# One Trainium2 core, a two-layer cross-attention and FFN network: the end of the attention and the last FFN written as one program in one drawn-up order

## The chip, the cores and the metric

The kernel runs on one core of one Trainium2 chip. The metric is the time of one execution on the device in microseconds (us), the median of several runs; less is better. TensorE is called PE here, VectorE DVE, ScalarE ACT, GpSimd POOL, and SyncE SP, as in the profile.

## The reference

The input x has 8 batches of 256 rows of 256 numbers, in float32. Four residual steps follow, each on the layer norm of x:

```python
x = x + _L0_xattn_ref(_layernorm(x), ctx_2048, mask_BxS2_bk0)       # masked softmax over 64 context rows
x = x + _L0_ffn_ref(_layernorm(x), up, up_b, down, down_b)          # MXFP4 weights, gelu, 256 -> 1024 -> 256
x = x + _L1_xattn_ref(_layernorm(x), ctx_2048, wq, ..., k_norm_w)   # 16 heads of 128, 4 key heads, 64 + 256 keys
x = x + _L1_ffn_ref(_layernorm(x), w_fc, w_proj)                    # 256 -> 1024 -> 256, int5 weights
```

The third step has RMS norm and rotary positions on queries and keys, a causal softmax over the rows themselves and 64 context rows, and an output product with wo. The last one quantises its two weight matrices in the kernel. For each block of 64 weights it tries 16 scales and keeps the one with the least square error, then rounds with it:

```python
for s in np.linspace(0.4, 1.0, 16):
    scale = base * s
    deq = clip(round(wb / scale), -15, 15) * scale
    err = sum((deq - wb) ** 2)
    ...                               # keep the scale of the least err
deq = clip(round(wb / best_scale), -15, 15) * best_scale
h = maximum(x @ (w_fc + (deq_fc - w_fc)).T, 0);  y = (h * h) @ (w_proj + (deq_proj - w_proj)).T
```

## The kernel before, in words

Products that need float32 quality are made of three bfloat16 or float16 products: each operand is split in a high part and a rest (names with hi and lo), and PE adds hi*hi, hi*lo and lo*hi in one PSUM bank. The high part is a copy by ACT, the rest a subtraction by DVE, which reads the high part: so a product's result goes PE, ACT, DVE, PE. PSUM is read by ACT and DVE alone.

There are three blocks, one after the other, each with its own program for the five engines and a point between them where all engines meet.

- `block_ab` (to L1701): the first attention and first FFN for all batches, and the first half of the scale search. All engines' work stands there in an order written out by hand, call by call.
- `block_c` (L1709 to L2225): the second attention. It is one software pipeline of steps. STEPS is 64: 8 batches by 8 pairs of heads. Its loop runs over s from FIRST = -8 to LAST = 67, and in each pass every engine does a fixed list of work for several stages at once: in pass s, PE projects keys and values of unit s+7 and queries of unit s+8, turns the queries of unit s+6, makes the scores of pair s+4, the probabilities times values of pair s+1, and the output product of pair s-1. `within` drops a call whose number is outside 0 to 63, so the passes -8 to -1 fill the pipeline (called the prologue below) and the last eleven drain it. A head's chain is: score (PE, L1850), maxima (DVE, L2122), biases (POOL, L2065), exps (ACT, L1947), inverses (DVE, L2131), highs (ACT, L1960), rests (DVE, L2140), a transposing DMA on SP's queue (L2209), values (PE, L1871 to L1879), values (ACT L1970, DVE L2158), finish (PE, L1897), and after eight pairs `add` to X (DVE, L2152).
- The second half of the search lies in block_c too: 64 units of 512 weights by one scale. Unit n has find_round (ACT, L98), find_distance (DVE, L105), find_square (ACT, L112) and find_total (DVE, L118). The loop gives unit s to pass s, so that unit 0 is in pass 0 and unit 63 in pass 63. After the loop DVE chooses the scale (`choose`, L128 to L132, five operations over 128x1024 or to 128x64).
- SP's queue holds, in each pass, move(s-1, 0), move_k(s+3) and move(s-1, 1): transposing DMAs of probabilities and keys. In pass 60 `weights()` stands between move_k and move: it waits until q_out and kv_out are full (all projections made, since the raw weights land in xT_hi and xT_lo) and loads w_fc and w_proj with two DMAs of 1 MB (L2200).
- `block_d` (L2228 to L2546): the last FFN. NCH = 8 chunks of 128x512 weights are dequantised: on DVE a product with the inverse step (L2451), two roundings (L2452, L2453) and a product with the step (L2455); on POOL the difference to the raw weight (L2430) and the sum (L2432); PE turns it (L2317), ACT and DVE split it (L2380, L2462). MADE is the order of the chunks. The rows are taken in NGR = 4 groups of 512 rows (two batches). A group has a layer norm (L2467 to L2477, the last on DVE, the root on POOL), its transposes (L2351), and for k from 0 to 7 an up product of 6 matmuls with 512 columns (L2328), relu, square, split (L2399, L2404 or L2491, L2409, L2496), and a down product of 12 matmuls with 256 columns (L2341). `add` adds the group's result to X (L2503), and SP stores it. Up results have two PSUM banks (p_h), the split squares two slots; the two halves of the transposed rows have a bank each.

Of the kernel before, what the change touches and what calls it, by code (L numbers as in the profile page):

```python
# [17 lines left out]
P = 128  # L18
# [116 lines left out]
def block_ab(nc, dr, sb):  # L135

    with ExitStack() as ctx:
# [52 lines left out]
        def quarter(i):  # L190
# [35 lines left out]
        piece_hi, piece_out, piece_lo, minus_set, turn_out, ctxT_out = (sem(x) for x in (  # L226
            "piece_hi", "piece_out", "piece_lo", "minus_set", "turn_out", "ctxT_out"))
# [13 lines left out]
        up_out, gelu_done, gelu_out, gelu_hi, down_out, ffn_added, bias_added = (sem(x) for x in (  # L241
            "up_out", "gelu_done", "gelu_out", "gelu_hi", "down_out", "ffn_added", "bias_added"))
# [101 lines left out]
        def _(pe):  # L344
# [73 lines left out]
            def gelu_rest(b, j):  # L418
                pe.wait_ge(gelu_hi, 4 * b + j + 1)
                pe.wait_ge(minus_set, 1)  # L420
                nc.tensor.matmul(p_h[j % 2][:], minus[:], gT_hi[:, 2 * j:2 * j + 2, :], start=False, stop=True,
                                 skip_group_check=True).then_inc(gelu_out, 1)

# [67 lines left out]

            def turn_rest(b):
                pe.wait_ge(turn_hi[0], b + 1)
                pe.wait_ge(minus_set, 1)
                nc.tensor.matmul(p_t[b % 2][:], minus[:], aT_hi[:, b % 2], start=False, stop=True,
                                 skip_group_check=True).then_inc(turn_out, 1)

            def ctx_rest_t(h):
                pe.wait_ge(ctxT_hi_done, h + 1)
                pe.wait_ge(minus_set, 1)  # L500
                nc.tensor.matmul(p_t[h][:].rearrange("p h s -> p (h s)"), minus[:], sb["ctxT_hi"][:, h], start=False,
                                 stop=True, skip_group_check=True).then_inc(ctxT_out, 1)
# [183 lines left out]
        def _(act):  # L686
# [57 lines left out]
            def turn_low(b):  # L744
                act.wait_ge(turn_out, b + 1)
                nc.scalar.copy(aT_lo[:, b % 2], p_t[b % 2][:]).then_inc(turn_lo[0], 1)

            def ctx_low(h):
                act.wait_ge(ctxT_out, h + 1)
                nc.scalar.copy(sb["ctxT_lo"][:, h], p_t[h][:].rearrange("p h s -> p (h s)")).then_inc(ctxT_lo_done, 1)  # L750

# [29 lines left out]

            def gelu_low(b, j):
                act.wait_ge(gelu_out, 2 * b + j // 2 + 1)
                nc.scalar.copy(gT_lo[:, 2 * j:2 * j + 2, :], p_h[j % 2][:]).then_inc(gelu_lo[j % 2], 1)
# [924 lines left out]
def block_c(nc, dr, sb):  # L1709


    with ExitStack() as ctx:
# [6 lines left out]
        def bank(name, shape):  # L1719
# [35 lines left out]
        p_kv = bank("p_kv", [P, 2, HD])  # L1755
# [12 lines left out]
        ld_raw, vc_set, vc_ready = sem("ld_raw"), sem("vc_set"), sem("vc_ready")  # L1768
        search_link, mean_done, root_done, k_turned, k_normed = (sem(x) for x in (
            "c_search_link", "mean_done", "root_done", "k_turned", "k_normed"))  # L1770
# [6 lines left out]
        FIRST, LAST = -8, STEPS + 3  # L1777
# [11 lines left out]
        def unit(g, B, t):  # L1789
            return 2 * (NG * B + g) + t  # L1790
# [5 lines left out]
        def _(pe):  # L1796
# [19 lines left out]
            @within  # L1816
            def project_kv(m):
                g, B, t = unit_of(m)
                part(pe, kv_act, m)
                part(pe, kv_dve, m)  # L1820
                w = [sb[k][:, :, g * 2 * HD:(g + 1) * 2 * HD] for k in ("wkv_hi", "wkv_lo")]
                three(p_kv[:].rearrange("p a d -> p (a d)"), xT(B, t), w).then_inc(kv_out, 1)
# [11 lines left out]
            def score(p, i):  # L1834
# [3 lines left out]
                pe.wait_ge(xq_lo, unit(g, b, 1) + 1)  # L1838
# [63 lines left out]
            for s in range(FIRST, LAST):  # L1902
# [6 lines left out]
                score(s + 4, 1)  # L1909

        @block.scalar
        def _(act):
# [67 lines left out]
            for s in range(FIRST, LAST):  # L1980
# [656 lines left out]
```

## Time and profile before

| | |
|---|---|
| median of 3 runs | 900.82 us (899.53 to 904.87) |
| the profiled execution | 903.7 us |
| its span, first to last instruction | 901.5 us |
| PE busy in it | 730.7 us (81%) |
| DVE busy | 790.3 us (88%) |
| ACT busy | 716.2 us (79%) |
| POOL busy | 433.2 us (48%) |
| granted TensorE clock, mean | 0.912 |
| first work of block_c on PE, DVE's last of it, first of block_d | 256.8, 769.9, 770.4 us |

The profile comes from one execution. Its times are microseconds from the first instruction. In the rows by stretch, each row is a stretch of time with its length, then for PE, PE's weight loads (PEld), DVE, ACT and POOL the busy time with the number of instructions in brackets, then the granted TensorE clock (1.00 is 2.4 GHz, 0.5 is 1.2 GHz), the mean busy share of the 16 DMA engines and the GB/s moved. A timeline row has the start, the duration, engine, line, operation, what it writes and reads, and in square brackets the idle time before it with what ended it. Durations of neighbours overlap, since an instruction starts before the one ahead has left the engine: what an instruction costs its engine is the distance between starts.

### The profile page before, as it was taken

The numbers are of one execution on the slowest core, as the hardware profiler recorded it, in microseconds if no ns is written. First come the engines' busy times: TensorE is split into PE (matmuls) and PEld (weight loads), VectorE is DVE, ScalarE is ACT, GpSimd is POOL, SyncE is SP. The second block draws the span as 40 slices with busy tenths as digits, with TensorE's granted clock in tenths as the row PEclk, the third lists the DMA queues.
The fourth block names the chain that finished last, engine by engine and source line by source line (L and its number), as shares of the span: only waits on it lengthen the run. The fifth ranks groups of instructions, "written<-read, shape, count | busy, mean of one in ns | idle before, by whom it ended". The sixth has DMA issues, their size and how long they took to land. (4 is left out here: it accounts for less than half of the span.)

```text
span 901.5 us, 19517 instructions
## 1 busy us (share of the span) xinstructions
PE 730.7 (81%) x5980; PEld 522.0 (58%) x5980; DVE 790.3 (88%) x1826; ACT 716.2 (79%) x2233; POOL 433.2 (48%) x855
## 2 busy tenths in 40 slices
PE   2774796589537899999999999999999866357997
PEld 2432574445314677777777777777777645235665
DVE  4799889888976899999999999999999958977664
ACT  2562799999936999999999999999999966234442
POOL 5632550264417666666666666666666610452000
PEclk9595896999758999999999999999999979579999
DMA  9412000011040554544544545444444572000001
GB/s 253 153 47 94 1 1 1 1 41 55 0 93 19 81 86 80 81 84 82 84 88 81 90 81 81 81 81 80 83 81 83 87 160 55 0 1 14 12 24 48
DMA packets 171206, 59.67 MB, mean 66 GB/s; under 512 B 155488, under 2 KB 169056, under 8 KB 170848
## 3 DMA queue, kind: packets, MB, share of 16 engines
q1 hardware_dynamic: 168176, 55.68, 31.4%
q10 hardware_dynamic: 2928, 2.75, 1.1%
q8 instruction: 49, 0.80, 0.4%
q14 instruction: 53, 0.43, 0.2%
HBM read 16.46 MB, written 2.10 MB: 21 GB/s over the span
## 5 line engine op out<-in xcount | busy, mean ns | idle before, releaser
L1947 ACT ACTIVATE c_p_s<-c_p_s,c_nbias,c_qrms 128x192 f32<-128x192 f32 (+1 forms) x256 | 213.4, 1121 | 0.5 <-POOL c_nbias L2065 0.5
L1947 ACT ACTIVATION_READ_ACCUMULATOR c_p_s<-c_p_s,c_nbias,c_qrms 128x1 f32 x256 | 171.0, 786 | 0.0
L1960 ACT ACTIVATE c_parts<-c_p_s,c_rinv 128x192 bf16<-128x192 f32 (+1 forms) x256 | 164.7, 1051 | 6.5 <-DMA c_pT<-c_parts 6.4
L112 ACT ACTIVATE off<-off,back 128x512 f32<-128x512 f32 x128 | 131.1, 1046 | 1.7 <-DVE off L105 1.6
L98 ACT ACTIVATE near<-mag,fifteen 128x512 uint8<-128x512 f32 x128 | 130.6, 1043 | 0.0
L1919 ACT ACTIVATE c_junk<-c_p_q 128x128 bf16<-128x128 f32 x256 | 105.1, 870 | 21.0 <-PE c_p_q L1801 21.0
L2140 DVE SCALAR_TENSOR_TENSOR c_parts<-c_p_s,c_rinv,c_parts 128x192 bf16<-128x192 f32 (+1 forms) x256 | 110.7, 474 | 6.8 <-ACT c_parts L1960 6.8
L2122 DVE TENSOR_REDUCE c_smax<-c_p_s 128x1 f32<-128x192 f32 (+1 forms) x256 | 95.1, 411 | 8.2 <-PE c_p_s L1850 8.2
L1850 PE MATMUL c_p_s<-c_kT,c_qT_hi 128*128 128x128 bf16 (+1 forms) x512 | 101.0, 248 | 0.0
L2065 POOL TENSOR_TENSOR c_nbias<-c_smax,c_qrms 128x2 f32<-128x2 f32 x128 | 25.2, 197 | 157.7 <-DVE c_smax L2122 157.7
L1919 ACT ACTIVATION_READ_ACCUMULATOR c_junk<-c_p_q 128x1 f32 x256 | 99.1, 798 | 0.0
L105 DVE SCALAR_TENSOR_TENSOR off<-mag,near 128x512 f32<-128x512 f32 x128 | 87.2, 691 | 2.8 <-ACT near L98 2.7
L118 DVE TENSOR_REDUCE err<-off 128x8 f32<-128x512 f32 x128 | 84.5, 670 | 3.6 <-ACT off L112 3.5
L2000 POOL TENSOR_TENSOR c_rot<-c_rc,c_rs 128x512 f32<-128x512 f32 x64 | 81.2, 1269 | 3.8 <-DVE c_rs L2089 3.8
L1970 ACT CAST vf_hi<-c_p_o 128x512 bf16<-128x512 f32 x64 | 74.9, 1170 | 5.5 <-PE c_p_o L1879 5.5
L2017 POOL TENSOR_TENSOR c_rms<-c_mean,neghalf 128x5 f32<-128x5 f32 x64 | 75.7, 1183 | 0.1
L1938 ACT CAST c_qT_hi<-c_p_xq 128x512 bf16<-128x512 f32 x64 | 74.5, 1164 | 1.0 <-PE c_p_xq L1830 1.0
L1897 PE MATMUL c_p_y<-wo_hi,vf_hi 128*128 128x256 bf16 x256 | 69.8, 273 | 0.1
L1897 PE MATMUL c_p_y<-wo_hi,vf_lo 128*128 128x256 bf16 x256 | 69.8, 273 | 0.0
L1897 PE MATMUL c_p_y<-wo_lo,vf_hi 128*128 128x256 bf16 x256 | 69.8, 273 | 0.0
L1848 PE MATMUL c_p_s<-kcT_hi,c_qT_hi 128*128 128x64 bf16 x256 | 49.6, 194 | 18.9 <-DVE c_parts L2140 11.6
L1850 PE MATMUL c_p_s<-c_kT,c_qT_lo 128*128 128x128 bf16 (+1 forms) x256 | 63.6, 248 | 0.0
(257 smaller groups left out, 2814.1 us busy)
## 6 DMA issues: line engine op xcount, KB each, us to landing
X<-in_x ACTq DMA_DIRECT2D x4, 512.0 KB, 11.5
a_stage_f<-in_wq SPq DMA_DIRECT2D x1, 2048.0 KB, 7.5
a_stage_f<-in_wo SPq DMA_DIRECT2D x1, 2048.0 KB, 8.4
c_pT<-c_parts SPq DMA_TRANSPOSE x128, 3.3
out<-X SPq DMA_DIRECT2D x8, 256.0 KB, 2.5
a_stage_f<-in_up SPq DMA_DIRECT2D x2, 512.0 KB, 8.9
a_stage_f<-in_down SPq DMA_DIRECT2D x2, 512.0 KB, 12.7
mag<-in_w_fc SPq DMA_DIRECT2D x1, 1024.0 KB, 15.1
```

What stands on the lines that cost most here:

```text
L98: self.nc.scalar.activation(self.near(n), self.mag(u), ACT.Relu, bias=self.sb["fifteen"][:, 0:1], scale=-float(INVERSES[self.first + b])). ...
L105: self.nc.vector.scalar_tensor_tensor(self.off(n), self.mag(u), -float(INVERSES[self.first + b]), self.near(n), ALU.mult, ALU.subtract).th ...
L112: self.nc.scalar.activation(self.off(n), self.off(n), ACT.Square, bias=self.sb["back"][:, x:x + 1], scale=float(SHRINKS[x])).then_inc(self ...
L118: self.nc.vector.tensor_reduce(self.sb["err"][:, self.first + b, u * self.CB:(u + 1) * self.CB], self.off(n).rearrange("p (a b) -> p a b", ...
L1850: last = nc.tensor.matmul(own, q[x], k[y], start=False, stop=m == 2, skip_group_check=True)
L1897: last = nc.tensor.matmul(p_y[:, t, :], o[x], w[y], start=j == 0 and i == 0 and t == 0 and n == 0, stop=h == NH - 1 and n == 2, skip_group ...
L1919: last = nc.scalar.activation(junk[:, r], p_q[:, r, :], ACT.Square, accum_out=ssq[:, t, r:r + 1])
L1947: last = nc.scalar.activation(s, s, ACT.Exp, bias=nbias[:, n % 4, t:t + 1], scale=qrms[:, 2 * j + i, t:t + 1], accum_out=rsum[:, n % 4, t: ...
L1960: last = nc.scalar.activation(parts[:, j % 2, i, at], p_s[n % 3][:, at], ACT.Copy, scale=rinv[:, n % 4, t:t + 1])
L2000: nc.gpsimd.tensor_tensor(rot[:, t, 0:REP], rc[:, 0:REP], rs[:, 0:REP], ALU.add).then_inc(q_rotated, 1)
L2122: last = nc.vector.tensor_reduce(smax[:, n % 4, t:t + 1], p_s[n % 3][:, OFF[t]:OFF[t] + ROW[t]], AX, ALU.max, negate=True)
L2140: last = nc.vector.scalar_tensor_tensor(parts[:, j % 2, i, ALL + OFF[t]:ALL + OFF[t] + ROW[t]], p_s[n % 3][:, at], rinv[:, n % 4, t:t + 1] ...
```

## The change

block_c and block_d become one block, `block_cd`.

- The loop runs only to CUT = 50 (passes -8 to 49). From there on each engine but SP has a written-out list of calls, in which the rest of the attention, the rest of the search, the choice of the scales, the dequantisation and the whole last FFN are mixed. In DVE's list the first is stat(0), the last add_ffn(3).
- The search is moved ahead by EARLY = 8 units: find_round(s + 8) and so on, so that unit 0 is in pass -8, unit 57 in pass 49, and units 58 to 63 stand at the head of the lists.
- SP's loop is kept as it was over all passes, but the two 1 MB loads become eight of 256 KB, one after each of the probability moves' first and second halves in passes 60 to 63; each pair of pieces has its own semaphore, which deq_unit waits for.
- The two roundings of the dequantisation go from DVE to POOL, and so does the last step of the layer norm (`normed`). (DVE functions of these names stand in the text but are not called.) `choose` is cut in its five operations, with other work between them.
- The FFN's tensors lie in space that attention's tensors leave: its weights in wq_hi and wq_lo, the dequantisation in mag, off and err, xn in wkv_hi, the squares in qT_hi and qT_lo. Each first use waits for the last reader. Up results now take turns in three banks (attention's score banks), the split squares have four slots, and the transposed rows one bank in place of two.
- Some functions of block_ab that nothing calls are taken out.

```diff
-def block_c(nc, dr, sb):
+def block_cd(nc, dr, sb, out):
...
-        FIRST, LAST = -8, STEPS + 3
+        FIRST, CUT = -8, 50
+        EARLY, LOADED = 8, STEPS - 4
...
+            def w_turn(q):
+                pe.wait_ge(wq_done, 2 * q + 2)
...
+            def up(i, k):
+                n = FK * i + k
+                if k == 0:
+                    pe.wait_ge(z_lo, DH * (i + 1))
+                if i == 0:
+                    pe.wait_ge(w_lo, MADE.index(k // 2) + 1)
+                if n < 3:
+                    pe.wait_ge(rest_done, 2 * STEPS - 2 + n)
+                part(pe, rect_done, n - 2)
...
-            for s in range(FIRST, LAST):
+            for s in range(FIRST, CUT):
...
+            project_kv(57)
+            turn_q(56)
+            finish(49)
+            project_q(58)
+            score(54, 0)
...
+            values(61)
+            up(0, 0)
+            w_turn(2)
+            finish(61)
+            up(0, 1)
+            values(62)
+            up(0, 2)
+            up(0, 3)
+            values(63)
+            w_turn(3)
+            finish(62)
+            finish(63)
+            w_turn(4)
+            down(0, 0)
...
+            up(1, 3)
+            w_turn(7)
+            up(1, 4)
+            down(0, 4)
...
         @block.scalar
...
-                find_round(s)
+                find_round(s + EARLY)
...
-                find_square(s)
+                find_square(s + EARLY)
...
         @block.gpsimd
...
+            def deq_round(q):
+                pool.wait_ge(deq_in, q + 1)
+                part(pool, deq_done, q - 1)
+                nc.gpsimd.tensor_scalar(tick[:, q % 2], unit[:, q % 2], MAGIC, MAGIC - QMAX, ALU.add, ALU.max
+                                        ).then_inc(deq_near, 1)
+                pool.wait_ge(deq_near, 2 * q + 1)
+                nc.gpsimd.tensor_scalar(whole[:, q % 2], tick[:, q % 2], MAGIC + QMAX, -MAGIC, ALU.min, ALU.add
+                                        ).then_inc(deq_near, 1)
...
+            deq_round(0)
+            deq_round(1)
+            w_change(0)
+            biases(61, 1)
+            w_change(1)
...
+            w_change(5)
+            deviation(1)
+            normed(1)
+            deq_round(6)
+            w_change(6)
+            deq_round(7)
+            w_change(7)
...
         @block.vector
...
-                find_total(s - 1)
+                find_total(s - 1 + EARLY)
...
-                find_distance(s)
+                find_distance(s + EARLY)
...
-            find.choose(dve, Link(dve, search_link))
+            stat(0)
+            rope_q(57)
...
+            choose_first()
+            choose_step()
+            turn_q(62)
+            maxima(60, 0)
+            maxima(60, 1)
+            maxima(61, 0)
+            deq_unit(0)
...
+            deq_unit(4)
+            rests(63, 1)
+            w_low(2)
...
         @block.sync
...
-            for s in range(FIRST, LAST):
+            for s in range(FIRST, STEPS + 3):
                 move(s - 1, 0)
                 move_k(s + 3)
-                if s + 3 == STEPS - 1:
-                    weights()
+                if 0 <= s - LOADED < NCH // 2:
+                    load(2 * (s - LOADED))
                 move(s - 1, 1)
-            sp.wait_ge(ld_raw, 32)
+                if 0 <= s - LOADED < NCH // 2:
+                    load(2 * (s - LOADED) + 1)
```

## Rows read from the trace of the kernel before

**Rows 1.** The kernel's stretches, columns as explained above.
```profile
90.00:240.00 150.00, 116.07 (x723) 76.51 (x722) 131.89 (x267) 140.88 (x309) 63.88 (x110) 0.88 0.05 15
...
256.80:299.30 42.50, 29.87 (x192) 18.14 (x193) 28.69 (x61) 22.93 (x107) 24.95 (x48) 0.79 0.36 69
299.30:671.50 372.20, 358.34 (x3459) 272.42 (x3458) 370.29 (x973) 370.57 (x1377) 236.54 (x510) 1.00 0.49 83
...
720.10:761.50 41.40, 30.26 (x270) 22.85 (x270) 28.00 (x65) 28.52 (x72) 3.04 (x12) 0.88 0.57 123
761.50:782.95 21.45, 2.85 (x14) 2.46 (x14) 20.29 (x33) 2.29 (x4) 5.82 (x6) 0.61 0.00 0
782.95:819.70 36.75, 23.84 (x127) 14.30 (x128) 30.97 (x51) 16.61 (x29) 20.25 (x15) 0.81 0.00 1
819.70:896.90 77.20, 71.60 (x502) 48.86 (x502) 45.93 (x85) 33.36 (x56) 3.11 (x4) 1.00 0.06 21
```

**Rows 2.** Timeline of DVE, one pass in the middle of block_c.
```profile
708.17 0.68 DVE L2084 TENSOR_TENSOR c_rc<-c_p_q,cosw 128x512 f32<-128x512 f32 x1
...
710.02 0.74 DVE L2122 TENSOR_REDUCE c_smax<-c_p_s 128x1 f32<-128x192 f32 x2
...
710.79 0.67 DVE L118 TENSOR_REDUCE err<-off 128x8 f32<-128x512 f32 x1
711.44 0.88 DVE L2140 SCALAR_TENSOR_TENSOR c_parts<-c_p_s,c_rinv,c_parts 128x192 bf16<-128x192 f32 x2
712.23 0.68 DVE L2113 TENSOR_TENSOR c_qT_lo<-c_p_xq,c_qT_hi 128x512 bf16<-128x512 f32 x1
...
713.61 0.68 DVE L105 SCALAR_TENSOR_TENSOR off<-mag,near 128x512 f32<-128x512 f32 x1
714.21 0.75 DVE L2122 TENSOR_REDUCE c_smax<-c_p_s 128x1 f32<-128x192 f32 x2
714.88 0.68 DVE L2158 TENSOR_TENSOR vf_lo<-c_p_o,vf_hi 128x512 bf16<-128x512 f32 x1
715.48 0.68 DVE L2084 TENSOR_TENSOR c_rc<-c_p_q,cosw 128x512 f32<-128x512 f32 x1
```

**Rows 3.** Timeline of ACT, the longest stop in attention's end.
```profile
737.27 0.84 ACT L1960 ACTIVATE c_parts<-c_p_s,c_rinv 128x192 bf16<-128x192 f32 x2 [6.40 <-DMA c_pT<-c_parts]
```

**Rows 4.** DMA issues: count, KB each, median us from issue to landing.
```profile
c_pT<-c_parts SPq DMA_TRANSPOSE x128, 3.3
...
xT_lo<-in_w_proj SPq DMA_DIRECT2D x1, 1024.0 KB, 9.2
```

**Rows 5.** The chain that ended last: start, us, what.
```profile
838.88 0.87 PE d_p_t L2351 x8
...
868.77 1.29 PE d_p_h L2328 x6
870.06 1.31 PE d_p_y L2341 x12
...
896.87 0.69 DVE X L2503
```

**Rows 6.** Timeline of DVE, the choice of scales and block_d's start.
```profile
762.88 1.86 DVE L128 TENSOR_REDUCE best<-err 128x64 f32<-128x1024 f32 x1
...
770.43 1.41 DVE L2467 BATCH_NORM_STATS2 d_stats<-X 128x6 f32<-128x256 f32 x4 [0.54 <-PEq L1712]
...
792.91 1.37 DVE L2452 TENSOR_SCALAR d_tick<-d_unit 128x512 f32<-128x512 f32 x1
794.32 0.43 DVE L2453 TENSOR_SCALAR d_near<-d_tick 128x512 f32<-128x512 f32 x1
```

**Rows 7.** Groups of POOL's instructions, whole span: busy us, mean ns | idle before.
```profile
L2430 POOL TENSOR_TENSOR d_moved<-d_deq,xT_lo 128x512 f32<-128x512 f32 x4 | 6.2, 1561 | 8.4 <-DVE d_deq L2455 8.4
L2432 POOL TENSOR_TENSOR d_wq<-xT_lo,d_moved 128x512 f32<-128x512 f32 x4 | 5.8, 1448 | 0.3
...
L1139 POOL TENSOR_SCALAR drop<-keep 128x512 f32<-128x512 f32 x1 | 0.6, 619 | 0.1
```

More of the change, by code:

```diff
@@ L1911, in _ @@
+            down(3, 6)
+            down(3, 7)
         @block.scalar
@@ new lines, in _ @@
+            maxima(54, 1)
+            values(51)
+            inverses(54, 0)
+            turn_q(57)
+            maxima(55, 0)
+            inverses(54, 1)
+            rope_k(58)
+            rests(54, 0)
+            rests(54, 1)
+            inverses(55, 0)
+            find_total(57)
+            rope_q(59)
+            maxima(55, 1)
+            rope_k(59)
+            rests(55, 0)
+            values(52)
+            maxima(56, 0)
+            inverses(55, 1)
+            maxima(56, 1)
@@ new lines, in _ @@
+            rope_q(62)
+            rope_k(63)
+            choose_far()
+            maxima(59, 0)
+            inverses(58, 1)
+            values(56)
+            turn_q(60)
+            maxima(59, 1)
+            choose_shrink()
+            inverses(59, 0)
+            values(57)
+            rests(58, 1)
+            rests(59, 0)
+            inverses(59, 1)
+            add(55)
+            turn_q(61)
+            rests(59, 1)
+            rope_q(63)
+            choose_first()
+            choose_step()
@@ new lines, in _ @@
+            turn_q(62)
+            maxima(60, 0)
+            maxima(60, 1)
+            maxima(61, 0)
+            deq_unit(0)
+            values(58)
+            turn_q(63)
+            inverses(60, 0)
+            inverses(60, 1)
+            deq_unit(1)
+            deq_scale(0)
+            rests(60, 0)
+            rests(60, 1)
+            values(59)
+            z_low(0, 0)
+            maxima(61, 1)
+            inverses(61, 0)
+            deq_scale(1)
+            rests(61, 0)
+            z_low(0, 1)
@@ new lines, in _ @@
+            inverses(61, 1)
+            maxima(62, 0)
+            maxima(62, 1)
+            w_low(0)
+            rests(61, 1)
+            inverses(62, 0)
+            deq_unit(2)
+            values(60)
+            rests(62, 0)
+            maxima(63, 0)
+            inverses(62, 1)
+            deq_scale(2)
+            w_low(1)
+            maxima(63, 1)
+            inverses(63, 0)
+            rests(62, 1)
+            deq_unit(3)
+            values(61)
+            rests(63, 0)
+            inverses(63, 1)
@@ L2600, in program @@
             block_ab(nc, dr, sb)
-        block_c(nc, dr, sb)
-        search.close()
-        block_d(nc, sb, out)
+        block_cd(nc, dr, sb, out)
 _OUT = (NB, S, D)
```

1316 lines of the change are left out of this document (1007 added, 309 removed).

## Prediction

> **What bounds the kernel now.** I read the busy shares by stretch first, then the timelines of DVE and ACT in one pass of block_c and at its end, then the chain that ended last, and last the groups of POOL. The busy shares split the span in three kinds [rows 1]. In the long middle (299.3 to 671.5) DVE and ACT are busy 370 of 372 us and PE 358: nothing in the change takes work from that stretch, so it stays. The reader is to see in the last four rows how it differs afterwards. While attention drains (720.1 to 761.5) DVE and ACT work 28 of 41.4 us. Then PE has 2.85 us of work in 21.45: it waits for the choice of the scales and the first weights, which DVE makes alone. Up to 819.7 PE still has only 24 of 36.75 us, at a granted clock of 0.81; the weights come at the pace of DVE's and POOL's dequantisation. Only from 819.7 on is PE the bound, 71.6 of 77.2 us at clock 1.00. So between 720 and 820 some 100 us hold 57 us of PE's work, and it is these holes the change can fill. One stop inside attention's end is the DMA queue's: ACT waits 6.40 us for a transposed probability tile [rows 3], just when the two 1 MB loads are on the way (the second takes 9.2 us to land, a transpose 3.3) [rows 4].
>
> **Part 1, the search ahead by eight units.** Each pass of the prologue gets one unit more: on DVE 0.60 for the distance and 0.65 for the total [rows 2], on ACT about as much. From 256.8 to 299.3 DVE is busy 28.7 and ACT 22.9 of 42.5 us [rows 1], so most fits in idle time. Not all: DVE's two operations stand in front of work that PE waits for, and ACT has hardly a gap in the last prologue passes. Lower bound 0, upper bound 8 x 1.25 = 10 us. I take 3.5: the early passes wait long for PE and swallow it (I count 0.6 there), the last three are nearly full and give some 1 us each. The middle is the same work shifted by eight units. On the original clock pass 50 begins on DVE at 671.5 (714.88 is the start of pass 56 [rows 2], six passes of 7.2 to 7.3 us earlier). With the change it begins at 671.5 + 3.5 = 675.0.
>
> **Part 2, DVE from the cut to the last rests.** This is the first leg of the path, since the order of DVE's list is fuller than PE's and ACT's there: up to the last rests, rests(63, 1), I count for the attention 7 ropes of queries and keys at 1.85 (708.17 to 710.02), 20 maxima with their inverses at 0.77, 22 rests at 0.79, 8 turned queries and 12 values at 0.60, 7 totals at 0.65, 6 distances at 0.60, one add at 0.6 [rows 2]: 13.0 + 15.4 + 17.4 + 12.0 + 4.6 + 3.6 + 0.6 = 66.6 us. New in between: the choice of the scales, 7.0 us (762.88 to 770.43 less 0.54 idle), the norm's statistics 1.7 (1.41 for the four rows [rows 6] and about 0.3 for their joining), step and inverse about 0.8, five deq_unit and four deq_scale at some 0.65, four rests of turned weights and rows at 0.60 (each an operation of 128x512 like those of [rows 2]): 7.0 + 1.7 + 0.8 + 5.9 + 2.4 = 17.8. Together 84.4 us. The roundings are not in it: POOL has them now. What idle time comes on top no row shows. Nearest is block_ab, also an order written out call by call: DVE is busy 131.9 of 150 us there [rows 1], which for 84.4 us of work would be 11.5 us idle. Below, it can be 0, as in the loop's middle. I take 6, between, since this list has more independent work beside each chain than the drain had, but each engine's list is strict: whatever waits holds back all behind it. So rests(63, 1) is done at 675.0 + 84.4 + 6.0 = 765.4.
>
> **Part 3, the loads.** The two 1 MB loads become eight of 256 KB, two per pass. SP issues them between transposes, and a transpose behind one waits for 256 KB, not for 2 MB: by the 9.2 us for the end of 2 MB [rows 4] about 1.2 us each. The single stop of 6.40 us [rows 3] goes; spread over a list with other work in it I count the eight small ones in the 6 us above. At the worst the whole 6.4 comes back (a rival below), at best nothing. The first pair is issued after moves of pair 59, whose rests stand 6.5 us ahead of deq_unit(0) in DVE's list: enough for 2.4 us of transfer. Behind rests(63, 1) no piece is left but the last pair ahead of its move; its transpose takes 3.3 [rows 4]: values(63) on PE starts at 768.7.
>
> **Part 4, PE from there to the end.** From values(63) on, PE's list holds 28 up products at 1.29 and 32 down products at 1.31 [rows 5], values and two finishes (by columns 15 and 2 x 12 of the down product's twelfths: 1.6 + 2.6), and 11 groups of four transposes at 0.44 (0.87 for eight [rows 5]) = 36.1 + 41.9 + 4.2 + 4.8 = 87.0 us. The first four up products already lie inside attention's end, where PE has room. Old losses per group of rows (each group's first down product waits for the add of the last one) show as 77.2 us for 71.6 of work [rows 1]; at that rate 6.8 us would be lost here. Three banks and four slots let up products run ahead while the add is made, and the list puts two of them there: I take 3.5, half; lower bound 0. The add, store and end take 901.5 - 896.87 = 4.6 us as before [rows 5]. Sum: 768.7 + 87.0 + 3.5 + 4.6 = 863.8 us span.
>
> **Part 5, does PE wait for weights?** The last chunk is needed at down(0, 4), which stands 24.5 us behind values(63) in the list: 793. POOL starts on chunk 0 after deq_unit(0), 62 us of DVE work behind the cut: 675 + 62 + 6 = 743. It does per chunk two roundings and two tensor operations. A rounding of 128x512 is not in the trace on POOL; the nearest row is a tensor_scalar of that size at 0.62, and at the other end stands a two-tensor operation at 1.56 [rows 7]. I take 0.62: same kind and size. A chunk is then 2 x 0.62 + 1.56 + 1.45 = 4.25 us, eight 34; one layer norm and the small ones between add 4, waits for DVE (chunk 2's unit stands 10 us behind chunk 1's) some 6. That ends at 787, and with turning and splitting 2 us more at 789: 4 us before PE needs it. At 1.56 per rounding it would be 15 us later, and PE late by 11.
>
> **The frame.** The profiled execution took 903.7 us for a span of 901.5, 2.2 more; the median of the runs, 900.82, is 0.3% below it. 863.8 + 2.2 = 866.0, less 0.3% = 863.3; rounded, 864 us, a gain of 4.1%. Cover lost elsewhere costs nothing: the point where all engines met between the blocks (0.54 us [rows 6]) and the 17 us in which PE and ACT stood still go, and what is late next is DVE's list, then PE's.
>
> **Rivals.**
> A. The order holds with no idle time: 6 and half of 3.5 us less, prologue at 1 instead of 3.5: 854. For it speaks the middle's 370 of 372; against it block_ab's 88% [rows 1].
> B. The pieces hold transposes as the big load did: 6.4 us [rows 3] come back: 870. Against it: each is an eighth, and a load has other work ahead of it.
> C. POOL sets the pace of the weights. DVE's rounding took 1.37 us at 792.91, when POOL was at work, and 0.43 at 794.32 [rows 6]: the two hold each other up, by as much as 0.9 us for an operation. In the new list DVE has deq_unit, deq_scale, squares and rests of 128x512, all reading two tensors from SBUF, beside POOL's 32 operations. If every one of these is held by 0.45 on average, 14 us; less the 4 of margin, 10 more: 874. The Trainium skill ("SBUF — State Buffer", Who interferes with whom) says this outright: the port pair that the two share is locked for a whole instruction, also when DVE reads two SBUF operands and POOL reads SBUF, and the loser waits to its end. The pair of rows agrees in kind. Against the full effect: POOL's means in block_d, 1.56 and 1.45 [rows 7], were taken beside a DVE that was busy 31 of 37 us [rows 1], so part of it is in the sum already.
> D. Slower than before: PE runs the FFN at its lower clock. From 761.5 to 782.95 the granted clock was 0.61, after PE had stood still, and 0.81 up to 819.7 with PE busy 65% [rows 1]. All 87 us at 1.2 GHz would cost 87 more. It takes 37 of the 87 us at the low level to lose the gain, from there on slower; all of it gives 951. Against it: in the 94 us from the cut to values(63) PE's list has 76 us of work, 81%, and after that it is nearly full. The old drain, 73% full (30.26 of 41.4), had 0.88, the middle, 96% full, 1.00 [rows 1]; no row stands between, and a clock of 0.88 in that leg would still leave PE behind DVE's list.
>
> **How the numbers follow.** The forecast has 0.54, A 0.12, B 0.11, C 0.18, D 0.05. The range: below, A's end with the bounds of the prologue and PE's losses, 864 - 6 - 3.5 - 3.5 = 851, a little more for counting errors in 84 us, 848; above, C and the upper bounds of idle time (5.5) and prologue (6.5) in part: 882. A measurement of this kernel can tell about 1% from no change; of D 0.03 lies over it and 0.02 within it, the rest is faster by more than 1%: 0.95, 0.02, 0.03.
>
> **What would show it.** Pass 50 on DVE some 3.5 us later than 671.5, with no idle time on DVE in the prologue's last passes: part 1. No wait over 3 us of any engine for a transposed tile: part 3; rests(63, 1) near 765 with DVE idle about 6 us from the cut: part 2. PE at clock 1.00 throughout, waiting less than 4 us for weights from then on, and 87 us of its work in about 90: parts 4 and 5. POOL's roundings near 0.62 us. Wrong it would be if DVE idles over 12 us in that leg, if PE waits for wq_done chunk by chunk (C), or if the clock falls after the cut (D).

## The result, and the profile after

The changed kernel takes 889.3 us (median, 888.7 to 892.7), the one before 900.2 beside it: a ratio of 0.9876, 95% interval 0.9834 to 0.9918. The sign was as forecast, the gain 1.2% where I had 4.1%. The span of the profiled execution is 886.9 us, its mean granted clock 0.922. Two executions of the experiments below, one of e_round_dve (974.3 us) and one of e_norm_add (926.7 us), ran at a granted clock of 0.81 and 0.82 and are not in their ratios.

The stretches after, cut at the points of my sum: from the first statistics on DVE to the end of the last rests, from there to PE's last wait for the norm, and to the first of the last two adds. The next three rows are 20 us each.

```profile
core 0: us, PE busy (x) PEld busy (x) DVE busy (x) ACT busy (x) POOL busy (x), PEclk, DMA share, GB/s
671.30:767.80 96.50, 76.25 (x705) 57.09 (x706) 84.49 (x205) 73.95 (x243) 70.56 (x101) 0.98 0.48 94
767.80:829.00 61.20, 43.72 (x259) 27.56 (x259) 33.14 (x63) 21.62 (x39) 50.95 (x36) 0.89 0.05 14
829.00:882.30 53.30, 53.23 (x386) 37.83 (x386) 30.74 (x48) 23.08 (x40) 0.00 (x0) 1.00 0.06 21
...
740.00:760.00 20.00, 13.15 (x140) 10.22 (x137) 15.28 (x37) 11.45 (x33) 16.92 (x15) 1.00 0.66 132
760.00:780.00 20.00, 12.41 (x80) 7.75 (x80) 10.91 (x17) 10.75 (x23) 18.54 (x12) 0.98 0.27 54
780.00:800.00 20.00, 15.81 (x99) 10.87 (x100) 11.19 (x22) 7.46 (x13) 16.15 (x13) 0.85 0.00 0
```

The hole of the old profile, in which PE had 2.85 us of work in 21.45 [rows 1], is gone. No engine waits 6 us for a transposed tile any more [rows 3]: the longest such wait from 690 us on is 0.3 us. But between 740 and 800 the fullest engine is now POOL, with 51.6 of 60 us, while DVE, PE and ACT all wait. What POOL does there is seen in its groups from 700 to 840 (busy us, mean ns | idle before), which answer to [rows 7]:

```profile
L2526 POOL TENSOR_SCALAR wkv_hi<-X,c_d_mv,c_d_rstd 128x256 f32<-128x256 f32 x16 | 21.9, 1380 | 0.3
L2533 POOL TENSOR_SCALAR mag<-mag 128x512 f32<-128x512 f32 x8 | 17.1, 2139 | 2.4 <-DVE mag L3049 1.9
L2536 POOL TENSOR_SCALAR mag<-mag 128x512 f32<-128x512 f32 x8 | 15.4, 1930 | 0.7
...
L2541 POOL TENSOR_TENSOR off<-mag,xT_lo 128x512 f32<-128x512 f32 x4 | 5.4, 1360 | 3.1 <-DVE mag L3064 3.1
L2544 POOL TENSOR_TENSOR err<-xT_lo,off 128x512 f32<-128x512 f32 x4 | 5.4, 1347 | 0.3
```

The roundings (L2533, L2536) take 2.14 and 1.93 us, not 0.62, and a row of the norm (L2526) takes 1.38. The roundings are slower than an operation with two tensors (L2541, L2544). The starts bear the durations out: 771.93 and 773.94 in the chain below are 2.01 us apart. Who waits for them is seen in DVE's timeline (in brackets the idle time and what ended it):

```profile
757.70 0.69 DVE L3064 TENSOR_TENSOR mag<-mag,near 128x512 f32<-128x512 f32 x1 [1.95 <-POOL mag L2536]
765.74 0.69 DVE L3064 TENSOR_TENSOR mag<-mag,near 128x512 f32<-128x512 f32 x1 [2.62 <-POOL mag L2536]
773.89 0.69 DVE L3064 TENSOR_TENSOR mag<-mag,near 128x512 f32<-128x512 f32 x1 [2.64 <-POOL mag L2536]
778.42 1.74 DVE L3064 TENSOR_TENSOR mag<-mag,near 128x512 f32<-128x512 f32 x1 [3.83 <-POOL mag L2536]
```

Each of these four is deq_scale, the product with the step. The last two stand in DVE's list ahead of the values of pair 63, whose high part ACT had ready at 773.4: attention's own last results wait behind the weights, and PE begins to finish that pair only at 781.42, after 6.90 us idle. The chain that ended last (start, us, what) shows the same from the other end:

```profile
763.78 1.93 POOL mag L2536
...
769.59 2.25 POOL mag L2533
771.93 1.93 POOL mag L2536
773.94 2.44 POOL mag L2533
776.46 1.94 POOL mag L2536
778.42 1.74 DVE mag L3064
...
810.82 6.17 POOL wkv_hi L2526 x4
```

### The profile page after: what moved, and what is told of

It is laid out like the page before. It is cut to its first block and busy times, and to the rows that moved or that the text cites. A ratio compares the mean times of both kernels' runs of the same rounds, so it can differ in the third digit from the quotient of the medians.

```text
span 886.9 us, 19482 instructions
## 1 busy us (share of the span) xinstructions
PE 723.6 (82%) x5915; PEld 519.3 (59%) x5980; DVE 776.1 (88%) x1794; ACT 715.0 (81%) x2233; POOL 496.6 (56%) x887
## 5 line engine op out<-in xcount | busy, mean ns | idle before, releaser
L2188 ACT ACTIVATE c_p_s<-c_p_s,c_nbias,c_qrms 128x192 f32<-128x192 f32 (+1 forms) x256 | 207.5, 1077 | 7.8 <-POOL c_nbias L2511 7.8
L2201 ACT ACTIVATE c_parts<-c_p_s,c_rinv 128x192 bf16<-128x192 f32 (+1 forms) x256 | 160.3, 1007 | 5.7 <-DVE c_rinv L2728 5.6
L2188 ACT ACTIVATION_READ_ACCUMULATOR c_p_s<-c_p_s,c_nbias,c_qrms 128x1 f32 x256 | 162.4, 742 | 0.0
L112 ACT ACTIVATE off<-off,back 128x512 f32<-128x512 f32 x128 | 128.8, 1033 | 5.1 <-DVE off L105 5.0
L98 ACT ACTIVATE near<-mag,fifteen 128x512 uint8<-128x512 f32 x128 | 127.8, 1023 | 2.2 <-PEq L137 2.2
L2511 POOL TENSOR_TENSOR c_nbias<-c_smax,c_qrms 128x2 f32<-128x2 f32 x128 | 27.9, 218 | 129.2 <-DVE c_smax L2719 128.9
L2160 ACT ACTIVATION_READ_ACCUMULATOR c_junk<-c_p_q 128x1 f32 x256 | 96.9, 765 | 0.0
L105 DVE SCALAR_TENSOR_TENSOR off<-mag,near 128x512 f32<-128x512 f32 x128 | 89.5, 709 | 2.9 <-ACT near L98 2.8
L2179 ACT CAST c_qT_hi<-c_p_xq 128x512 bf16<-128x512 f32 x64 | 71.5, 1117 | 3.9 <-PE c_p_xq L1867 3.9
L2211 ACT CAST vf_hi<-c_p_o 128x512 bf16<-128x512 f32 x64 | 72.0, 1125 | 2.0 <-PE c_p_o L1916 2.0
```

The lines of the kernel that those rows point to most:

```text
L98: self.nc.scalar.activation(self.near(n), self.mag(u), ACT.Relu, bias=self.sb["fifteen"][:, 0:1], scale=-float(INVERSES[self.first + b])). ...
L105: self.nc.vector.scalar_tensor_tensor(self.off(n), self.mag(u), -float(INVERSES[self.first + b]), self.near(n), ALU.mult, ALU.subtract).th ...
L112: self.nc.scalar.activation(self.off(n), self.off(n), ACT.Square, bias=self.sb["back"][:, x:x + 1], scale=float(SHRINKS[x])).then_inc(self ...
L2160: last = nc.scalar.activation(junk[:, r], p_q[:, r, :], ACT.Square, accum_out=ssq[:, t, r:r + 1])
L2188: last = nc.scalar.activation(s, s, ACT.Exp, bias=nbias[:, n % 4, t:t + 1], scale=qrms[:, 2 * j + i, t:t + 1], accum_out=rsum[:, n % 4, t: ...
L2201: last = nc.scalar.activation(parts[:, j % 2, i, at], p_s[n % 3][:, at], ACT.Copy, scale=rinv[:, n % 4, t:t + 1])
```

## The experiments

The question was why an operation of POOL with one tensor is three times as long as the row I had priced it by. Theory 1: POOL's time goes by the pair of operations that the instruction applies. Theory 2 (rival C): DVE holds POOL up at a port to SBUF that the two share. Then the other parts, each alone. Unless said otherwise a run is compared with the kernel before, on the same chip.

**Other pairs in the same places (e_pairs).** The 16 calls get 14 different pairs; the weights are meaningless with them, and only the duration of each call is read, from one execution.

```diff
-                nc.gpsimd.tensor_scalar(tick[:, q % 2], unit[:, q % 2], MAGIC, MAGIC - QMAX, ALU.add, ALU.max
+                nc.gpsimd.tensor_scalar(tick[:, q % 2], unit[:, q % 2], *FIRSTS[q]
...
-                nc.gpsimd.tensor_scalar(whole[:, q % 2], tick[:, q % 2], MAGIC + QMAX, -MAGIC, ALU.min, ALU.add
+                nc.gpsimd.tensor_scalar(whole[:, q % 2], tick[:, q % 2], *SECONDS[q]
```

> The changed kernel with another pair of operations in each of POOL's 16 rounding calls (the weights it makes are meaningless; only the duration of each call is read), all 128x512 float32 with constants: (mult,max) (mult,min) (add,max) (mult,mult) (add,mult) (mult,subtract) (subtract,mult) (add,add) and (max,mult) (min,mult) (min,add) (mult,add) (max,min) (subtract,add) (mult,mult) (mult,add). Theory 1: pairs of add and mult alone take 0.6 to 0.7 us, those with max or min 1.9 or more; pairs with subtract are either. Theory 2: all take 1.8 to 2.1 where DVE is busy with two tensors, whatever the pair.

POOL's timeline, in the order of the calls (L2540 the first of a chunk, L2543 the second), from the third chunk on:

```profile
753.49 1.94 POOL L2540 TENSOR_SCALAR mag<-mag 128x512 f32<-128x512 f32 x1 [1.87 <-DVE mag L3056]
755.51 1.93 POOL L2543 TENSOR_SCALAR mag<-mag 128x512 f32<-128x512 f32 x1
761.50 0.62 POOL L2540 TENSOR_SCALAR mag<-mag 128x512 f32<-128x512 f32 x1
762.20 0.62 POOL L2543 TENSOR_SCALAR mag<-mag 128x512 f32<-128x512 f32 x1
766.59 1.06 POOL L2540 TENSOR_SCALAR mag<-mag 128x512 f32<-128x512 f32 x1
767.74 1.93 POOL L2543 TENSOR_SCALAR mag<-mag 128x512 f32<-128x512 f32 x1
769.63 1.93 POOL L2540 TENSOR_SCALAR mag<-mag 128x512 f32<-128x512 f32 x1
771.64 1.93 POOL L2543 TENSOR_SCALAR mag<-mag 128x512 f32<-128x512 f32 x1
788.26 1.92 POOL L2540 TENSOR_SCALAR mag<-mag 128x512 f32<-128x512 f32 x1
790.26 0.62 POOL L2543 TENSOR_SCALAR mag<-mag 128x512 f32<-128x512 f32 x1
794.61 2.47 POOL L2540 TENSOR_SCALAR mag<-mag 128x512 f32<-128x512 f32 x1
797.16 0.62 POOL L2543 TENSOR_SCALAR mag<-mag 128x512 f32<-128x512 f32 x1
```

Read against the lists in the expectation: (add,max) 1.94 and (min,add) 1.93; (mult,mult) and (mult,add) 0.62; (add,mult) 1.06; (max,min), (mult,subtract) and (subtract,add) 1.93; (subtract,mult) 1.92 and (mult,mult) 0.62; (add,add) 2.47 and (mult,add) 0.62. The first two chunks, with a max or a min in every pair, took 1.93 or 1.94 each. So there are two prices, 0.62 and 1.93, for operands of one size, type and number: theory 1. Two calls are longer, each one instruction only. (add,mult) at 1.06 ran while a DVE operation was stretched to 1.63 us; the row that my forecast took, L1139 [rows 7], is (add,mult) too and took 0.62. (add,add) at 2.47 is another matter, as DVE's rows beside it show:

```profile
794.61 0.68 DVE L3121 TENSOR_TENSOR c_qT_lo<-c_qT_hi,c_qT_lo 128x512 bf16<-128x512 f32 x1
797.82 0.69 DVE L3071 TENSOR_TENSOR mag<-mag,near 128x512 f32<-128x512 f32 x1 [2.53 <-POOL mag L2543]
```

DVE had nothing running from 795.3 to 797.8, and POOL's call ended at 797.1: at least 1.8 us of it is its own. So (add,add) goes with the slow pairs, against theory 1's expectation for add and mult alone; the fast pairs are those of a mult with a mult or an add.

**The fast pairs for the rounding (e_multadd).** The clipping to -15 to 15 is left out.

```diff
-                nc.gpsimd.tensor_scalar(tick[:, q % 2], unit[:, q % 2], MAGIC, MAGIC - QMAX, ALU.add, ALU.max
+                nc.gpsimd.tensor_scalar(tick[:, q % 2], unit[:, q % 2], 1.0, MAGIC, ALU.mult, ALU.add
...
-                nc.gpsimd.tensor_scalar(whole[:, q % 2], tick[:, q % 2], MAGIC + QMAX, -MAGIC, ALU.min, ALU.add
+                nc.gpsimd.tensor_scalar(whole[:, q % 2], tick[:, q % 2], 1.0, -MAGIC, ALU.mult, ALU.add
```

> The changed kernel, but POOL's two roundings take the pairs (mult 1.0, add magic) and (mult 1.0, add minus magic) in place of (add, max) and (min, add): the clipping to -15..15 is left out, sizes, types, places and order stay. Theory 1, the pair of operations sets POOL's time: each rounding falls from 1.93 us to about 0.62, as the (mult, add) rows of 128x512 on POOL in the first block; 16 of them give POOL 21 us back, DVE's waits for them before rests(63,1) (7.1 us) go, and the time is 865 to 875 us. Theory 2, DVE holds POOL up at a shared port: the pair does not matter, a rounding stays at 1.8 to 2.1 us and the time within 0.5% of 889.

870.7 us, ratio 0.9681 (0.9636 to 0.9727). POOL's groups from 700 to 880:

```profile
L2526 POOL TENSOR_SCALAR wkv_hi<-X,c_d_mv,c_d_rstd 128x256 f32<-128x256 f32 x16 | 21.9, 1378 | 0.3
L2533 POOL TENSOR_SCALAR mag<-mag 128x512 f32<-128x512 f32 x8 | 6.2, 772 | 3.1 <-DVE mag L3049 3.1
L2536 POOL TENSOR_SCALAR mag<-mag 128x512 f32<-128x512 f32 x8 | 5.3, 658 | 0.7
```

2.14 and 1.93 us became 0.77 and 0.66, beside the same work on DVE; the norm, left as it was, has its 1.38. The excess over 0.62 is all of POOL's time that theory 2 can claim here: 8 x 0.15 + 8 x 0.04 = 1.5 us. (The expectation calls the row of 0.62 in the first block (mult, add); L1139 of the kernel reads `ALU.add, ALU.mult`.)

**The fast pair for the norm (e_norm_add).** X + (-mean) in place of X - mean, with one small operation more per group.

```diff
+                nc.gpsimd.tensor_scalar(nmean[:], mv[:, :, 0], -1.0, 1.0, ALU.mult, ALU.mult)
...
-                    last = nc.gpsimd.tensor_scalar(xn[:, t, :], X[:, GT * i + t, :], mv[:, t, 0:1], rstd[:, t:t + 1],
-                                                   ALU.subtract, ALU.mult)
+                    last = nc.gpsimd.tensor_scalar(xn[:, t, :], X[:, GT * i + t, :], nmean[:, t:t + 1], rstd[:, t:t + 1],
+                                                   ALU.add, ALU.mult)
```

> The changed kernel with the last step of the layer norm on POOL as (add of the negated mean, mult) in place of (subtract, mult), with one small operation more per group for the negated means. Theory 1 (the pair sets the time): each row of 128x256 falls from 1.24 to 1.50 us to about 0.55, as in the first block; four groups give POOL 14 us back, of which those of groups 1 to 3 stand on the path to the transposes PE waits for: 877 to 884 us. Theory 2 (port): it stays over 1.2 us and the time at 889.

883.8 us, ratio 0.9808 (0.9763 to 0.9853). The interval overlaps that of the changed kernel, but the three executions in the ratio (880.8 to 883.9) all lie below the changed kernel's four (888.7 to 892.7).

```profile
L2528 POOL TENSOR_SCALAR wkv_hi<-X,c_d_nmean,c_d_rstd 128x256 f32<-128x256 f32 x16 | 12.0, 761 | 0.3
```

1.38 became 0.76. My 0.55 is the price of most of them: the median of the sixteen is 0.55, the longest 2.04. In the first block of the changed kernel's trace the same form has means of 0.66 and 0.76 in its two groups. So some of them are stretched, by 0.2 us for an instruction in the mean, 3.3 us in sixteen; that DVE does it fits theory 2 and was not tried by itself.

**Roundings on DVE (e_round_dve), and with the fast norm (e_both).**

```diff
         @block.gpsimd
-            deq_round(0)
...
         @block.vector
             deq_unit(0)
+            deq_round(0)
...
```

> The changed kernel with the two roundings of each chunk back on DVE, right behind deq_unit; nothing else moves. Under both theories POOL loses 16 x 1.93 = 31 us of work and stops being the bound; DVE gets 8 x 1.8 = 14 us (1.37 and 0.43 each, the rows of before), six of the eight chunks before values(63), +11 us, less the 7.1 us that it waited for POOL. If POOL was what held the weights: no wait of PE up to 829 any more and 868 to 878 us. If the weights are held by something else than POOL, the time stays near 889 or rises by DVE's extra work to 893.

> Roundings on DVE and the norm on POOL as (add, mult) together. If POOL alone held the FFN up, this is near what I forecast for the change: rests(63,1) at 768 to 773, PE waits under 5 us from there on, 862 to 872 us. If another wait takes POOL's place (ACT's copies or DVE's list), it is not below the better of the two single edits by more than 3 us.

The roundings on DVE alone give a ratio of 0.9745 (0.9688 to 0.9802), some 878 us (its executions have 874.7, 875.0 and 881.7). With the fast norm it is 866.8 us, ratio 0.9632 (0.9597 to 0.9667), where the fast norm by itself had 883.8: far more than 3 us under either single edit, so no other wait took POOL's place. The roundings cost DVE 8 x (0.55 + 0.55) = 8.7 us there.

**All pairs fast, everything in its place (e_allfast).** The edits of e_multadd and e_norm_add together, the clipping left out again.

> The changed kernel with all of its places kept (roundings and norm on POOL), but in the fast pairs: the roundings as (mult, add) twice, with the clipping left out, and the norm as (add, mult). This is the kernel that my forecast priced: 0.62 us for each rounding and no charge for the norm beyond the small ones. If the price of POOL's operations was the only wrong term, it takes what I forecast, 862 to 867 us, less than the 870.7 us with the fast roundings alone by up to 6. If something else is missing too, as the 10 us between rests(63,1) and the end that the run with the fast roundings had over my sum, it stays at 869 to 872.

861.4 us, ratio 0.9574 (0.9553 to 0.9595). This is the kernel whose price I had forecast as 864. Between it and the changed kernel's 889.3 stand only the pairs of operations, with one small operation more per group of rows.

```profile
720.00:770.00 50.00, 42.25 (x367) 31.91 (x366) 47.76 (x97) 36.36 (x99) 38.03 (x52) 0.97 0.52 106
770.00:820.00 50.00, 47.76 (x334) 32.64 (x333) 34.21 (x68) 24.48 (x44) 23.43 (x29) 1.00 0.07 22
```

DVE is the fullest up to 770, PE behind it, as the forecast had it; PE's longest wait for POOL in the FFN is 1.04 us. What DVE waits for POOL's roundings is seen in its eight products with the step, from 735 to 830, first in the changed kernel, then here:

```profile
L3064 DVE TENSOR_TENSOR mag<-mag,near 128x512 f32<-128x512 f32 x8 | 7.6, 956 | 23.8 <-POOL mag L2536 23.8
```

```profile
L3066 DVE TENSOR_TENSOR mag<-mag,near 128x512 f32<-128x512 f32 x8 | 7.1, 893 | 2.8 <-POOL mag L2538 2.8
```

The waits fall from 23.8 to 2.8 us, while the products themselves are stretched nearly as much as before (0.96 and 0.89 us, against 0.68 for most operations of this size).

**Part 1 alone, on the kernel before (e_search8), and a second profile of before (e_before_again).**

```diff
-                find_round(s)
+                find_round(s + 8)
...
-                find_distance(s)
+                find_distance(s + 8)
```

> The kernel before with the search alone moved ahead by eight units (part 1 of the change): units 0 to 7 in the prologue, 56 to 63 in passes 48 to 55, none in the drain. My forecast charged the prologue 3.5 us; the trace of the changed kernel shows no charge. If the prologue takes it for nothing, pass 50 begins on DVE at 671 to 672, and DVE and ACT have 1.25 us less in each of eight passes from 56 on: 892 to 896 us. If my 3.5 us are real, pass 50 begins at 675 and the time is 895 to 900.

> The kernel before, unchanged, a second profiled execution. The profiled execution shown of before took 903.7 us, 3.3 above the median of the 13 runs beside the two single edits (900.4). The search alone moved ahead took 3.6 us from the stretch up to the last block in its profile, but its median (900.7) is that of before. If a typical execution of before begins its second attention or ends its last FFN some 3 us sooner than the one shown, the profiles can't be subtracted to 3 us and the gain of 3.6 may be none; if both stretches are as long here (421.6 us from that block's first instruction to the rope of pass 50, 131 us from the last block's first statistics to the end), they can.

900.7 us against 900.4: ratio 1.0012 (1.0000 to 1.0024), no gain. In the profile the last block's first statistics came 3.6 us sooner, and the prologue seemed to cost nothing. The second profile of before (899.7 us) explains it: from the second attention's first instruction to the rope of pass 51 (the expectation calls it pass 50) it has 418.1 us where the first has 421.6, while the last block's 131.7 us are near the first's 131.1. The eight first rope operations of queries in the second attention, by ns min/median/max and first to last start, for before, before again and the search ahead:

```profile
L2084 DVE TENSOR_TENSOR c_rc<-c_p_q,cosw x8: 620/681/693, 265.4 to 307.3; 128x512 f32<-128x512 f32 x8
```

```profile
L2084 DVE TENSOR_TENSOR c_rc<-c_p_q,cosw x8: 620/688/692, 265.3 to 304.3; 128x512 f32<-128x512 f32 x8
```

```profile
L2084 DVE TENSOR_TENSOR c_rc<-c_p_q,cosw x8: 668/680/692, 264.9 to 306.5; 128x512 f32<-128x512 f32 x8
```

And the stretch from 280 to 300 in the two executions of before, the one shown and the second:

```profile
280.00:300.00 20.00, 16.25 (x144) 11.75 (x145) 15.08 (x44) 15.97 (x66) 13.59 (x29) 0.83 0.20 40
```

```profile
280.00:300.00 20.00, 13.94 (x145) 9.89 (x144) 17.75 (x53) 18.27 (x74) 15.85 (x35) 1.00 0.32 51
```

The execution I had forecast from had PE at 0.83 in its prologue, the other at 1.00 (so had the run with the search ahead), with 44 against 53 operations of DVE done. The rows fit the clock as the cause: the fourth rope starts 21.7 us after the block's first instruction in both, the fifth, the first one behind 280, after 28.6 against 26.5 us, the eighth 3.0 us later by the clock of the profile. The profile of e_pieces, without the search ahead and at 0.83 there too, has its eighth after 50.1 us. That is two executions against one, and nothing was changed to test it. Counted from the block's first instruction (257.65, 257.50, 256.56), the eighth rope starts after 49.7, 46.8 and 49.9 us: the search ahead costs 3.1 us against the second execution (the changed kernel, also at 1.00, has 50.0), and its gain in the drain, 2 to 3 us (from the rope of pass 51 to the choice of the scales 83.6, 82.7 and 80.7 us), only pays that back.

**Part 3 alone (e_pieces), with part 1 (e_search8_pieces), and undone in the new list (e_both_2loads).**

```diff
-                for i, (w, raw) in enumerate(zip(("w_fc", "w_proj"), raw_weights(sb))):
-                    sp.dma_start(raw.rearrange("p (k n) -> p k n", k=(FK, DH)[i]),
-                                 dr[w].rearrange("(k p) n -> p k n", p=P)).then_inc(ld_raw, 16)
...
+                if 60 <= s < 64:
+                    piece(2 * (s - 60))
                 move(s - 1, 1)
+                if 60 <= s < 64:
+                    piece(2 * (s - 60) + 1)
```

> The kernel before with the raw weights alone changed: eight loads of 256 KB, two in each of passes 60 to 63, one behind each transposition of probabilities, in place of two of 1 MB in pass 60. If the big loads made ACT's stop of 6.40 us for a transposed tile, it goes and 3 to 6.4 us come back: 894 to 898 us. If the small loads hold the transposes up as long in sum: within 1 us of 900.2.

> The kernel before with both single edits: the search eight units ahead and the loads in eight pieces. With the search ahead alone ACT still stood 6.74 us at the loads. If that stop hid the search's gain, both together give more than their sum (0 and 5.8 us): 889 to 892 us. If the search ahead is worth nothing in the drain because the heads' chain and not the work sets it: 894 to 896, as with the pieces alone.

> The kernel with the roundings on DVE and the norm as (add, mult), but with the raw weights loaded by two transfers of 1 MB in pass 60 as before (part 3 undone). If a transposed tile has to wait for them as in the kernel before, an engine stops for some 6 us in pass 60 and the time is 870 to 873 us. If the fuller list covers the stop with other work: 866 to 868.

The pieces alone: 894.6 us, ratio 0.9938 (0.9917 to 0.9959), 5.8 us; with the search ahead 896.1 us, ratio 0.9949 (0.9928 to 0.9970): both together are the pieces alone, since the search ahead gives nothing on its own. The two big loads in the fuller list cost 8.0 us (874.8 against 866.8 of e_both): more than in the old kernel, where I had expected the same 6.4 or nothing. DVE's and PE's timelines of that run show why, and the stop is not ACT's any more:

```profile
742.19 0.69 DVE L3043 TENSOR_TENSOR mag<-xT_hi,near 128x512 f32<-128x512 f32 x1 [4.89 <-DMA xT_lo<-in_w_proj]
```

```profile
744.55 0.58 PE L1909 MATMUL c_p_o<-c_pT,c_v_hi 128*128 128x512 bf16 x1 [5.86 <-DVE vf_lo L2749]
```

DVE stands with deq_unit(0) until the whole second load has landed, since each chunk there waits for both loads; everything behind it in the list waits too. With pieces it needs the first pair only. How much of the 8.0 us a finer wait on the two big loads would save was not tried.

**A version of both (e_mix).** The norm is the fast one. Of the rounding POOL adds magic in a fast pair, DVE clips, and takes the subtraction of magic into the product with the step. Nothing is left out.

```diff
-                nc.gpsimd.tensor_scalar(tick[:, q % 2], unit[:, q % 2], MAGIC, MAGIC - QMAX, ALU.add, ALU.max
+                nc.gpsimd.tensor_scalar(tick[:, q % 2], unit[:, q % 2], 1.0, MAGIC, ALU.mult, ALU.add
...
+                nc.vector.tensor_scalar(whole[:, q % 2], tick[:, q % 2], MAGIC - QMAX, MAGIC + QMAX, ALU.max, ALU.min
...
-                nc.vector.tensor_tensor(blocks(deq[:, q % 2]), blocks(whole[:, q % 2]), wide(step, q), ALU.mult
+                nc.vector.scalar_tensor_tensor(blocks(deq[:, q % 2]), blocks(whole[:, q % 2]), -MAGIC, wide(step, q),
+                                               ALU.add, ALU.mult).then_inc(deq_done, 1)
```

> Norm as (add, mult) on POOL; of the rounding POOL does only (mult 1.0, add magic), a pair that took 0.62 to 0.77 us, then DVE clips with (max, min) and the product with the step takes the subtraction of magic with it; nothing is left out. DVE's chunk is three operations in place of four, POOL's three in place of two. If DVE's list is what is late in the version with the roundings on DVE: 1 to 5 us less than its 866.8 us, 862 to 866. If the two more handovers between the engines cost as much as they save: 866 to 869.

864.0 us, ratio 0.9588 (0.9571 to 0.9604): the fastest that computes the whole reference, 4.1% under before and 2.8% under the changed kernel. By the medians it is 2.7 us under e_both, as expected if DVE's list was what was late there; its four executions (863.2 to 865.1) all lie below those of e_both (866.2 to 868.0), which were taken on another chip.

```profile
L3066 DVE SCALAR_TENSOR_TENSOR mag<-mag,near 128x512 f32<-128x512 f32 x8 | 6.8, 848 | 0.3
...
L3062 DVE TENSOR_SCALAR mag<-mag 128x512 f32<-128x512 f32 x8 | 3.3, 415 | 1.6 <-POOL mag L2535 1.6
```

DVE's clip with max and min takes 0.42 us, a pair for which POOL takes 1.93 (the lines are of DVE's groups from 700 to 840).

## Why the prediction was wrong

The sum was 675.0 + 90.4 + 93.8 + 4.6 = 863.8 us of span; the profile has 671.3 + 96.5 + 114.5 + 4.6 = 886.9.

**The step that failed is in part 5: the price of a POOL rounding.** I took 0.62 us, "same kind and size", with 1.56 as the other end. It is 2.14 and 1.93, outside both ends. A chunk is 2.14 + 1.93 + 1.31 + 1.43 = 6.8 us in place of 4.25, eight of them 20 us more. The norm was mis-sized too. One of its four groups stood in my sum of POOL's work, at 4 us together with the small operations; its four rows alone are 5.5 us. For the norms of groups 2 and 3, which come after the last weights, the sum had no term at all. PE waits for the norm three times, 5.5 us in all, the last time up to 829.0. I had "4 us before PE needs it"; the last change of a weight ended at 808.7, where PE needed it at 793 by my list. The price is shown by e_pairs, and what it costs by e_allfast: 27.9 us by the medians with nothing but the pairs changed and the clipping left out (rounding alone 18.6, norm alone 5.5). The row I took it from is (add, mult), L1139 of the kernel before. The calls in the diff read (add, max) and (min, add), and I looked at the size only.

**Rival C had the right place and the wrong mechanism.** Its sign came in another form. It is DVE that waits chunk by chunk for POOL's rounding, 8 times and 23.8 us in all; PE waits for a changed weight three times, 4.2 us in all. Hold-ups between the two engines are there, but small, and nearly the same when the 27.9 us are gone. Of POOL's time they are 4.9 us in e_allfast (8 x 0.15 + 8 x 0.04 + 16 x 0.21). DVE's 16 products of the dequantisation (deq_unit and deq_scale) have 4.5 us more than 16 x 0.68 in the changed kernel and 3.8 in e_allfast, 0.28 and 0.24 each, where rival C counted 0.45. The Trainium skill ("SBUF — State Buffer", Who interferes with whom) makes the loser wait for the other's whole instruction; the rows agree in that single instructions stretch (DVE's product with the step is 0.69 us, and 1.74 at 778.42), but not as the reason of the 25 us. The Trainium skill ("GPSIMD Engine Reference", Engine selection) says of elementwise operations on GpSimd that one with a single input runs at roughly line rate. For the pairs at 0.62 this may pass, beside DVE's 0.42 for (max,min); for those at 1.93 the measurement decides against it.

**Part 1: the amount right, from a wrong base.** 3.5 us forecast, 3.1 measured. As I had expected, DVE was nearly full in the last prologue passes (19.68 of 20 us from 280 to 300). But pass 50 began at 671.3, not 675.0: the profiled execution I added it to had 3.0 us more in its prologue, at PE's low clock, and it began the second attention 1.2 us later (257.65 against 256.43). Here the error of 3.7 us made up for part of the other.

**Part 2: the work was right, the idle time not.** 84.4 us of work forecast, 84.49 measured (some 1.6 of it stretched operations of the dequantisation). Idle I had 6 us, it was 12.0, of which 7.1 are waits for POOL's roundings up to there. In e_allfast the same leg took 87.8 us, from 670.2 to 758.0: 83.30 of work and 4.5 idle.

**Part 3: the stop went, as forecast.** 6.4 us was its length, 5.8 the gain in the old kernel. The 8.0 us in the new one came by another wait, DVE's for both big loads, which my sum didn't know.

**Part 4: nearly.** From the last rests to the first of the last adds I had 93.8 us; e_allfast has 96.5, from 758.0 to 854.5, and the changed kernel 114.5. From 829.0 on PE is busy 53.23 of 53.30 us at clock 1.00: there the losses between groups are gone, with three banks and four slots (not tried apart). Rival D came only in small: the clock fell to 0.85 from 780 to 800, after PE's waits, and was 1.00 again from 829 on. Rival A is refuted by 12.0 us idle, and by the 4.5 that are left in e_allfast; B by the missing stop. How much the lower clock adds between 780 and 820 was not tried by itself; it goes with the waits that e_allfast takes away (clock 1.00 from 770 to 820).

**How near e_allfast comes is partly luck.** Its 861.4 us against my 864 is not each term met. It began pass 50 at 670.2, 4.8 us before my 675.0; the first leg was 2.6 us shorter than my 90.4, the second 2.7 us longer than my 93.8.

## What to carry to other kernels

An operation that is moved to another engine is priced by a row of that engine with the same operations in it, not only of the same size; where there is none, the upper end of its price must be some times the nearest row (here it was three times). A list in strict order makes a slow helper engine expensive beyond its own work: its late result blocks everything behind the first instruction that needs it, here the attention's last values. And before a sum is hung on one profiled execution, its granted clock by stretch says whether it was a typical one: 3 us of this base were a slow prologue, as far as two executions show.

## What the runs showed of the hardware

- POOL's tensor_scalar on 128x512 float32 has two prices: 0.62 us for (mult,mult), (mult,add) and (add,mult) (the last in L1139 of the first block; one of 1.06 beside a stretched DVE operation), 1.93 for a pair with max, min or subtract in either place. (add,add) was seen once, at 2.47, at least 1.8 of it with DVE idle. With 128x256 and values per partition (add,mult) is 0.55 at the median and 0.76 in the mean beside DVE's work at the end, (subtract,mult) 1.38 there. So x - m costs almost double x + (-m) there.
- DVE has no such gap that these runs show: its (max,min) took 0.42 us on 128x512 (e_mix), its (add,max) 0.43 to 1.37 and its (min,add) 0.43 (the kernel before).
- POOL and DVE stretch single instructions of each other's: in e_allfast 4.9 us of POOL's time in 32 operations and 3.8 of DVE's in 16. That it is the one beside the other that does it is read from the rows, not tried.
- The search ahead costs the prologue 3.1 us although DVE and ACT stood idle for a third and nearly half of it [rows 1], and a prologue with clock 0.83 from 280 to 300 was 2.9 and 3.3 us longer than one at 1.00 (two executions against one).
